# First feed forward as one run of 224 pairs of tiles instead of three runs of 64, 80 and 80

**Profiler page.** One profiled execution on the slowest core, in us unless ns is written; L12 is line 12 of the kernel. 1 busy time (PEld: TensorE's weight loads), 2 busy tenths in 40 slices (PEclk: granted clock), 3 DMA queues, 4 the chain that ended last, 5 costly groups with the idle time before them and its releaser, 6 DMA issues.

```text
span 1760.0 us, 38548 instructions
## 1 busy us (share of the span) xinstructions
PE 1401.5 (80%) x9699; PEld 1131.0 (64%) x9699; DVE 1033.7 (59%) x4280; ACT 1046.5 (59%) x3169; POOL 1112.5 (63%) x1171
## 2 busy tenths in 40 slices
PE   1248989898997999999999999999467777777737
PEld 0137878887886666676666766677256666666635
DVE  4325545553443788888988898888533333333325
ACT  0028857775765777777777777777235544455520
POOL 5766735677770527676767676643657777777750
PEclk9999989998998999999999999999679999899969
DMA  9967867787886602121212121111154444444438
GB/s 376 386 211 224 245 186 217 232 245 200 227 226 178 207 19 64 57 66 59 64 59 66 57 64 59 52 40 40 62 153 136 139 134 137 134 138 139 131 112 358
DMA packets 255858, 259.59 MB, mean 147 GB/s; under 512 B 34080, under 2 KB 230816, under 8 KB 253088
## 3 DMA queue, kind: packets, MB, share of 16 engines
q1 hardware_dynamic: 212496, 166.86, 31.7%
q0 software_dynamic: 43008, 90.25, 15.6%
q10 hardware_dynamic: 144, 0.03, 0.0%
HBM read 126.45 MB, written 130.55 MB: 146 GB/s over the span
## 4 chain that ended last, share of the span: by engine, by line
PE 24%; DVE 16%; issue 10%; POOL 9%; DMA 6%; ACT 2%; SPq 1%; DVEq 0%; POOLq 0%; ACTq 0%
POOL y_rows L1324 7%; PE bank L778 5%; PE bank L766 4%; PE bank L788 4%; DMA y_rows<-ys,e_index 4%; PE bank L799 4%; DVE neg_max L974 4%; DVE prob L984 3%; PE bank L759 2%; DMA parts<-y_rows 2%; PE bank L808 2%; POOL placed_rows L195 2%; PE bank L368 1%; DVE rows_of L574 1%; DVE ctxT L992 1%
## 5 line engine op out<-in xcount | busy, mean ns | idle before, releaser
L1324 POOL DMA_INDIRECT y_rows<-ys,e_index x320 | 310.0, 969 | 112.5 <-issue 77.7
L195 POOL DMA_INDIRECT placed_group<-xr,index x256 | 246.7, 964 | 142.0 <-issue 77.0
L195 POOL DMA_INDIRECT placed_rows<-xr,index x256 | 259.7, 1015 | 117.6 <-issue 73.7
L387 DVE SCALAR_TENSOR_TENSOR z_e_h<-bank,z_xg,z_e_silu 128x96 f32<-128x96 f32 x448 | 121.3, 312 | 248.8 <-ACT z_e_silu L379 233.7
L883 ACT ACTIVATE prob<-bank,neg_max 128x256 f32<-128x256 f32 x512 | 237.0, 472 | 31.0 <-DVE neg_max L974 29.9
L368 PE MATMUL bank<-expert_s,z_e_xT 128*128 x896 | 197.0, 344 | 14.7 <-ACT z_e_xT L359 7.5
L974 DVE TENSOR_REDUCE neg_max<-bank 128x2 f32<-128x512 f32 x256 | 174.4, 682 | 27.1 <-PE bank L778 27.0
L706 POOL DMA_INDIRECT rows_of<-y_group,index_y x160 | 153.8, 962 | 46.9 <-issue 46.0
L984 DVE TENSOR_SCALAR prob<-prob,row_inv 128x256 f32<-128x256 f32 x512 | 168.2, 370 | 9.0
L891 ACT ACTIVATE probT<-bank 128x512 f32<-128x512 f32 x256 | 153.4, 599 | 31.3 <-PE bank L788 16.0
L788 PE MATMUL bank<-ident,prob 128*128 128x128 f32 x1024 | 163.6, 283 | 5.7 <-DVE prob L984 1.4
(11 more groups left out here) (238 smaller groups left out, 3214.9 us busy)
## 6 DMA issues: line engine op xcount, KB each, us to landing
z_xg<-placed_group SPq DMA_DIRECT2D x448, 96.0 KB
xg<-placed_rows SPq DMA_DIRECT2D x320, 104.0 KB
y_group<-z_ys SPq DMA_DIRECT2D x224, 128.0 KB
placed_group<-zeros SPq DMA_DIRECT2D x3, 6144.0 KB, 19.8
parts<-y_rows SPq DMA_DIRECT2D x16, 1024.0 KB, 20.6
expert_s<-in_expert_w SPq DMA_DIRECT2D x4, 2560.0 KB
placed_rows<-zeros SPq DMA_DIRECT2D x1, 6656.0 KB
y_rows<-ys,e_index POOLq DMA_INDIRECT x320
```

The source lines that it names most:

```text
L195: self.nc.gpsimd.indirect_dma_start(out=table, out_offset=bass.IndirectOffsetOnAxis(ap=self.index[:, r, s, k:k + 1], axis=0), in_=self.xr[ ...
L387: last = self.nc.vector.scalar_tensor_tensor(out=self.h_s[:, q % 2, n, :], in0=self.gate_of(q)[:, n, F:GU], scalar=self.xg[:, (2 * q + n) ...
L1324: nc.gpsimd.indirect_dma_start(out=y_rows, out_offset=bass.IndirectOffsetOnAxis(ap=e_index[:, c // IDX_GROUP % IDX_SLOTS, c % IDX_GROUP:c ...
```

**Old kernel.**

| | us |
|---|---|
| median of 3 runs | 1758.98 (1752.64 to 1760.26) |
| the profiled execution, its own time | 1761.77 |
| its span in the profile | 1760.0 |
| mean granted TensorE clock | 0.948 |
| products z_e_h of group 0: first and last start | 117.4 and 238.93 |
| products z_e_h of group 1: first and last start | 250.53 and 405.31 |
| products z_e_h of group 2: first and last start | 417.77 and 558.6 |
| start of the attention's first rows in the chain of waits | 565.54 |

**Computes.**

```
x = x + 0.5 * ffn(layernorm(x))
x = x + attention(layernorm(x))
x = x + 0.5 * ffn(layernorm(x))

ffn(x):                              # E = 64 experts, F = 96, top 8
    probs = softmax(x @ gate_w.T)
    top_w, top_i = top_k(probs, 8)
    top_w = top_w / sum(top_w)
    out = sum over the 8 picked experts e of top_w[e] * ((silu(x @ wg[e]) * (x @ wu[e])) @ wd[e])
```

**Patch.** The three loops over groups become one loop over all pairs on TensorE, ScalarE and VectorE. The pairs at which batches are routed and lists are made are written out. SyncE keeps nine pairs between a load and a store, but at a change of group stores all but the last four pairs of the old group ahead of the first load of the new one, and the four after every second load.

```diff
-            LIST_ROOM = 12
...
-            def routed(g):
-
-                first, stop = (BEFORE if g == 0 else FROM[g + 1]), (FROM[g + 2] if g < LAST else FROM[g + 1])
-                count = max(stop - first, 1)
-                each = (len(PAIRS_OF[g]) - LIST_ROOM) // count
-                return {PAIR_FROM[g] + each * n: first + n for n in range(stop - first)}
-
-            ROUTED = {q: r for g in range(len(GROUPS)) for q, r in routed(g).items()}
-            LIST_FROM = [PAIR_FROM[g + 1] - LIST_ROOM for g in range(LAST)]
+            ROUTED = dict(zip((0, 8, 16, 24, 32, 53, 62, 74, 86, 98, 110), range(BEFORE, BATCH)))
+            LIST_FROM = (41, 119)
+            ALL_PAIRS = range(PAIR_FROM[-1])
+            HEAD_START, CAUGHT_UP = 5, 2 * (STORE_BEHIND - 5)
...
+                stored = 0
                 for g, pairs in enumerate(PAIRS_OF):
+                    while g and stored <= pairs.start - HEAD_START:
+                        expert.store(sp, stored, PAIR_FROM[g - 1], y_group[g - 1])
+                        stored += 1
                     sp.wait_ge(lists[g].ready, 1)
                     wait_placed(sp, FROM[g + 1])
                     for q in pairs:
                         expert.load(sp, q, placed_group[g], SHORT_ROW)
-                        if q - STORE_BEHIND in pairs:
-                            expert.store(sp, q - STORE_BEHIND, pairs.start, y_group[g])
-                    for q in pairs[-STORE_BEHIND:]:
-                        expert.store(sp, q, pairs.start, y_group[g])
+                        if stored <= q - STORE_BEHIND or (g and q - pairs.start < CAUGHT_UP and (q - pairs.start) % 2):
+                            of = g if stored >= pairs.start else g - 1
+                            expert.store(sp, stored, PAIR_FROM[of], y_group[of])
+                            stored += 1
+                for q in range(stored, ALL_PAIRS.stop):
+                    expert.store(sp, q, PAIR_FROM[LAST], y_group[LAST])
...
-                for g, pairs in enumerate(PAIRS_OF):
-                    if g >= 1:
-                        pe.wait_ge(lists[g].ready, 1)
-                    later = lists[g + 1].on_pe(pe) if g < LAST else None
-                    for q in range(pairs.start - 3, pairs.stop):
-                        expert.on_pe(pe, q, pairs)
...
+                later = [a_list.on_pe(pe) for a_list in lists[1:]]
+                for q in range(-3, ALL_PAIRS.stop):
+                    if q + 2 in PAIR_FROM[1:-1]:
+                        pe.wait_ge(lists[PAIR_FROM.index(q + 2)].ready, 1)
+                    expert.on_pe(pe, q, ALL_PAIRS)
...
-                for pairs in PAIRS_OF:
-                    for q in range(pairs.start - 3, pairs.stop + 1):
-                        expert.on_act(act, q, pairs)
...
+                for q in range(-3, ALL_PAIRS.stop + 1):
+                    expert.on_act(act, q, ALL_PAIRS)
...
-                for g, pairs in enumerate(PAIRS_OF):
-                    if g >= 1:
-                        dve.wait_ge(lists[g].ready, 1)
-                    later = lists[g + 1].on_dve(dve, cnt[g + 1], cnt0[g + 1]) if g < LAST else None
-                    for q in range(pairs.start - 2, pairs.stop):
-                        expert.on_dve(dve, q, pairs)
...
+                later = [lists[n].on_dve(dve, cnt[n], cnt0[n]) for n in range(1, len(GROUPS))]
+                for q in range(-2, ALL_PAIRS.stop):
+                    if q + 2 in PAIR_FROM[1:-1]:
+                        dve.wait_ge(lists[PAIR_FROM.index(q + 2)].ready, 1)
+                    expert.on_dve(dve, q, ALL_PAIRS)
```

More of the change, by code:

```diff
@@ L1184, in _ @@
                 pe.wait_ge(experts_in, 16 * 4)
-                for g, pairs in enumerate(PAIRS_OF):
-                    if g >= 1:
-                        pe.wait_ge(lists[g].ready, 1)
-                    later = lists[g + 1].on_pe(pe) if g < LAST else None
-                    for q in range(pairs.start - 3, pairs.stop):
-                        expert.on_pe(pe, q, pairs)
[L1191 to L1198, removed]
+                later = [a_list.on_pe(pe) for a_list in lists[1:]]
[3 more added lines that the diff above has]
+                    expert.on_pe(pe, q, ALL_PAIRS)
+                    if q - 1 in ROUTED:
+                        router.turn(pe, ROUTED[q - 1])
+                    if q - 3 in ROUTED:
+                        router.logits(pe, ROUTED[q - 3])
+                    if q - 6 in ROUTED:
+                        router.rank(pe, ROUTED[q - 6])
+                    for n in range(LAST):
+                        if q in range(LIST_FROM[n] + 1, LIST_FROM[n] + 11, 2):
+                            next(later[n])
             @block.scalar
@@ L1206, in _ @@
                     router.exp(act, r)
-                for pairs in PAIRS_OF:
-                    for q in range(pairs.start - 3, pairs.stop + 1):
-                        expert.on_act(act, q, pairs)
[L1210 to L1215, removed]
+                for q in range(-3, ALL_PAIRS.stop + 1):
+                    expert.on_act(act, q, ALL_PAIRS)
+                    if q - 2 in ROUTED:
+                        router.take_xT(act, ROUTED[q - 2])
+                    if q - 4 in ROUTED:
+                        router.take_logits(act, ROUTED[q - 4])
+                    if q - 5 in ROUTED:
+                        router.exp(act, ROUTED[q - 5])
             @block.vector
@@ new lines, in _ @@
+                later = [lists[n].on_dve(dve, cnt[n], cnt0[n]) for n in range(1, len(GROUPS))]
[3 more added lines that the diff above has]
+                    expert.on_dve(dve, q, ALL_PAIRS)
+                    if q in ROUTED:
+                        router.norm(dve, ROUTED[q], 2)
+                    if q - 5 in ROUTED:
+                        router.pick(dve, ROUTED[q - 5])
+                    if q - 7 in ROUTED:
+                        r = ROUTED[q - 7]
+                        router.slots(dve, r, cnt[group_of(r)])
+                    if q - 8 in ROUTED:
+                        router.weigh(dve, ROUTED[q - 8])
+                    for n in range(LAST):
+                        if q in range(LIST_FROM[n], LIST_FROM[n] + 12, 2):
+                            next(later[n], None)
+                    if q < 0:
+                        continue
+                    g = next(g for g, pairs in enumerate(PAIRS_OF) if q in pairs)
+                    j, o = divmod(q - PAIR_FROM[g], 10)
+                    if o == 5 and j < GROUPS[g]:
+                        finding = index_y_of(FROM[g] + j, g)
+                    if o in (5, 7, 9) and j < GROUPS[g]:
+                        next(finding, None)
+                    j, o = divmod(q - PAIR_FROM[g] + 1, FOLD_EVERY)
+                    if g == LAST and o == 0 and 1 <= j <= FOLDS_BEFORE:
+                        dve.wait_ge(g_in[(j - 1) % 2], 2 * TOP_K * 16 * ((j - 1) // 2 + 1))
+                        folding = fold_rows(dve, j - 1, rows_of[:, (j - 1) % 2, :, :, :], folded, 3 * (j - 1), combined)
+                    if g == LAST and 1 <= j <= FOLDS_BEFORE and o < 4:
+                        next(folding, None)
```

**Forecast.** TensorE's stops at changes of group were taken as the loss, the next stage starting only after this one. 7.5 - 1 + 3 = 9.5 us off 1758.98 gave 1749.5 us, range 1742 to 1757.

**Outcome.** The edit cost 0.52% of the run time.

| | before | after |
|---|---|---|
| median, us | 1757.71 (14 runs) | 1766.44 (14 runs, 1760.54 to 1772.31) |
| ratio, with its 95% interval | 1 | 1.0052 (1.0040 to 1.0063) |
| span of the profiled execution, us | 1760.0 | 1766.2 |
| mean granted TensorE clock | 0.948 | 0.940 |

The change makes the kernel slower by half a per cent, 8.7 us. All of it comes before the attention: counted in the traces, the last product `z_e_h` of the first feed forward starts at 565.2 us instead of 558.3, 6.9 us later, where the spans differ by 6.2 us.

What follows compares the result with a forecast made beforehand.

Steps and rivals of the forecast that it cites:

- The second change: First feed forward, into the third group: stop of about 10.5 us shrinks to about 3 us, 7.5 us won.
- The first change: First feed forward, into the second group: GpSimd's placing holds the loads; the next product moves about 1 us later.
- The routing of batch 10: Moves ahead of the first stop into slack; at roughly 2.4 us a batch, with part of batch 11, 3 us won.
- The way to the slower side: After each change, interleaved stores make some ten pairs wait 2 to 3 us each; about 1768 us, chance of slower 0.07.

**Why the prediction was wrong.**

The forecast was 1749.5 us, 9.5 us faster; the kernel came out 8.7 us slower (ratio 1.0052, 1.0040 to 1.0063).

**The main cause** has two halves. First, the new schedule puts work where it delays the pairs. The last part of each list leaves a stop at a change of group, where it cost next to nothing (0.6 us at the second stop), for the busy pairs, and the routing of batch 10, which came behind the first stop, is put ahead of it, where it delays the end of the first group. The kernel before, with only the pairs of routing and list-making taken from the change, took 1.0054 (1.0039 to 1.0069) of its time, about 9.5 us more, as much as the whole change. Second, the one run of pairs, which was to pay for that by removing the stops, removed hardly anything, since SyncE issues the first loads of a new group behind five stores that wait for results. With only that order freed at the second change, so that a store stays nine pairs behind the load there too, the stop vanished: from the product of pair 136 to that of pair 152, with the change of group at pair 144, it took 27.5 us, against 36.2 in the changed kernel and 38.6 before. That kernel took 1758.54 us, 1.0011 (0.9995 to 1.0027) of before. It still had the new schedule, which would explain why it only broke even; no run freed the loads without that schedule.

**The second change: a stop of 3 us stays, 7.5 us are won.** This term was mis-sized: pairs 136 to 152 got 2.4 us shorter. I had named the order of stores and loads, but reckoned one pair of lateness for it. The trace shows two waits, 4.72 us before tile 144 and 2.33 us before tile 146. The ten slots for loaded tiles are no help when the loads are not issued: the loads of pair 143 went out at 404.1 us and the next ones at 414.10, though the list had been ready since 394.0. The Trainium skill, page "DMA: Bandwidth & Descriptors", section "Anatomy of one DMA — SWDGE (gpsimd) path", says that DMA engines do not wait on semaphores, and that any wait happens on the issuing sequencer before dispatch. The trace of SyncE's transfers agrees: a store that waits holds back the load behind it, here for 10 us.

**The first change: bound by GpSimd's placing, so it stays where it is, 1 us later.** The first product of the second group came 4.3 us later, at 254.8 us instead of 250.5. The bound was read rightly as to GpSimd, which ended its placing at 241.6 us in the changed kernel and 240.9 before. It was not the only one. Before, the last store of the old group went out at 242.0 us, the list was ready at 242.5 and the loads followed at 243.81: pairs and list were as late as the placing. In the changed kernel the loads came at 247.23.

**The routing of batch 10 moves ahead of the first stop, where there is slack, and 3 us are won.** This step failed outright. There was 1.8 us between last store and first load, and no slack for a batch. In the changed kernel the store of pair 59 was the last to come, at 245.7 us; with batches 10 to 13 routed a few pairs later load 64 went out at 244.43. In the kernel before with the new schedule, load 64 came 11.0 us late; without batch 10 in front of it (and with the old second group) 2.6 us late. Up to there the two kernels differ in batch 10 alone, and from product 54 to product 63 they took 22.0 us with it and 15.0 without. So a batch ahead of this stop costs about 7 us, where I had put 2.4 for a batch and nothing for its new place. Part of a batch's price is on ScalarE: in the changed kernel's trace batch 10 brings two table loads of 1.28 us, at 240.00 and 242.16 us, and the products there start 4.35 us apart (239.58 and 243.93). The Trainium skill, page "ScalarE: Activation LUTs", section "What ACT_TABLE_LOAD costs", gives 1283 ns for one; this trace agrees with 1.28 us. Over the middle of the second group, pairs 75 to 136, the changed kernel took 124.1 us instead of 119.4, though one batch less is routed there.

**The term that was missing.** I counted the early list as free. It is work: the last part of the third group's list holds VectorE for 3.3 us, and the two products around it stand 4.55 us apart in the changed kernel. Before, it ran from 405.87 to 409.21 us, behind the last product, at 405.31. In the kernel before, making only this list 13 pairs earlier, with the batches of the second group closer together, cost 0.38% (0.26 to 0.50), about 6.7 us; its stop took 11.9 us instead of 12.5, so leaving the stop gave back 0.6 us. Making only the second group's list 11 pairs earlier, with batches 6 to 9 closer together, cost 0.26% (0.15 to 0.36).

**The way to the slower side** that I named ended at 1768 us, near the measured 1766.44, by interleaved stores that make some ten pairs wait after each change. The order of stores was a cause, but the waits were two or three at a change and not ten (4.38, 1.24 and 0.42 us at the first, 4.72 and 2.33 at the second), and the other cause was not in it: that the time came near is luck. With a chance of 0.07 for slower it was far underrated.

**What stays open.** The parts do not add up. The schedule alone cost 0.54%; the one run of pairs with its order of stores, but batches routed at their old pairs and the lists two pairs early, took 1762.29 us, a ratio of 1.0036; and both together cost 0.52%. Part of it can be read: in one run load 64 follows the store of pair 59 and not that of pair 63, and came 3.4 us late, not 11.0. Where the one run by itself loses 0.36% is not shown; its trace has the last product only 1.3 us later than before. How the schedule's 0.54% divides between batch 10, the lists and the closer routing is not isolated either: the two runs that moved one list each also moved batches. And a profile is one execution. From product 144 to product 223, which have the same instructions in both, the kernel before took 140.5 us and its variant with the second group's list early 136.6; the trace of that variant ended 5.6 us sooner than that of before, though its median is 3.2 us later than the median beside it. So differences of up to 4 us between two traces prove nothing here over a long stretch; what the causes rest on are the ratios, and waits and stops read within one trace.

**What to carry to other kernels.**

Before work is moved out of a stall, ask what it does there: work that runs while the pipeline stands still anyway can be nearly free, and it has a price once it is among busy stages. The list's last part cost 0.6 us in the stop and held VectorE for 3.3 us among the pairs. Where one sequencer issues both loads and stores, a store that waits for a result delays every load behind it; a prefetch buffer of ten is as good as empty if the loads ahead of a border are issued only after the stores before it. When a stop is put down to the last thing that came, look at what came just before it as well: here placing, list and last store lay within 2 us of each other, and relieving one leaves the next.

**What the runs showed of the hardware.**

TensorE's granted clock was at its lower level (0.50, 1.2 GHz) in more places after than before, and not only at the stops. Between 117 and 555 us the trace of the kernel before has five such stretches, three of them away from the changes of group; that of the changed kernel has eleven, eight of them away from the changes. One came at 396.5 us, behind the 2.27 us wait at the list's last part: from 396.6 to 399.8 us the granted clock was 0.50, and TensorE's pair of turns took 0.63 us instead of 0.38. Over 280 to 390 us it was 0.94 after and 0.97 before, 0.94 in the changed kernel with the loads freed at the second change, and 0.95 in the kernel before with the third group's list early. So a short wait among busy pairs can cost more than its own length. How much of the whole loss goes through the clock is not isolated.
